# Four-layer conditional transformer block: the glu product, some layer-norm scalings and residual sums on GpSimd, and gates broadcast by transfers

### What does this kernel compute?

```python
# layer 0: masked self attention with rotary positions, cross attention, gelu MLP; each sum gated
x = x + g_msa * self_attn(ln(x) * (1 + sc) + sh)
x = x + g_x * cross_attn(ln(x) * (1 + sc) + sh, ctx)
x = x + g_mlp * mlp(ln(x) * (1 + sc) + sh)
# layer 1: window attention, cross attention over the 16 best keys, swiglu
x = x + g_msa * window_attn(...)
top_s, top_i = top_k(scores, 16); attn = softmax(top_s)      # "top-16"
x = x + g_mca * (attn @ v_of(top_i) @ w_co + b_co)
u = h @ w_m1 + b_m1; a, b = split(u)
x = x + g_mlp * ((silu(a) * b) @ w_m2 + b_m2)
# layer 2: cross attention
x = x + (cross(ada_ln(x), ada_ln(ctx)) @ Wp + bp)
# layer 3: self attention, cross attention, gelu MLP
```

### What does the change do?

The eight gates were spread over the partitions by a VectorE product (`diag`), a TensorE product with ones and a ScalarE copy each; now one transpose and one copy give them as 32 rows, which one transfer writes to memory and eight transfers read back to all partitions. In phase 5 the second half of the swiglu goes through `a_bank`, ScalarE adds its bias into a two-deep buffer `UB`, and GpSimd multiplies. GpSimd also does the layer-norm scaling of phases 5 and 6, and the residual sums of phase 5, whose gated term VectorE leaves in `TMPX`. `UB` and `TMPX` lie in tiles that only the masked attention used.

```diff
+POOL_NORM, POOL_SUM, POOL_REST = (5, 6), (5,), ()
-GATE_AT = [4, 10, 12, 16, 20, 24, 28, 36]
+AT_GATE_ROWS, AT_GATES = 4, 8
...
 # TensorE
-            pe.wait_ge(xn_ready, LN_NTH[p, s] + 1)
+            pe.wait_ge(xn_ready[LN_NTH[p, s] % 2], LN_NTH[p, s] // 2 + 1)
...
-                    pe.matmul(d_bank[i % 3][:, :], wt(w1, NT + c), h_of(p, s), start=True, stop=True
-                              ).then_inc(d_filled, 1)
+                pe.matmul(a_bank[i % 4][:, :], wt(w1, c), h_of(p, s), start=True, stop=True).then_inc(a_filled, 1)
...
                 if glu:
-                    pe.wait_ge(d_drained, D_OF["up", p, s, NT - 1] + 1)
+                    pe.wait_ge(glu_done, NT * (s + 1))
...
-                for n, g in enumerate(GATE_AT):
-                    if q == g + 1:
-                        pe.wait_ge(set_dve, DVES[f"diag{n}"])
-                        i = a_new(("gate", n))
-                        pe.matmul(a_bank[i % 4][:, :], ONES[:, :], DIAG[:, n % 2, :, :].rearrange("p a b -> p (a b)"),
-                                  start=True, stop=True).then_inc(a_filled, 1)
+                if q == AT_GATE_ROWS:
+                    pe.transpose(a_bank[i % 4][0:len(GATES) * B, 0:C], GCOL[:, :, :].rearrange("c n b -> c (n b)"),
+                                 IDF[:, :]).then_inc(a_filled, 1)
 # ScalarE
+            def second_half(p, s):
+                for c in range(NT):
+                    i = a_next(("up", p, s, NT + c))
+                    since(act, glu_done, NT * s + c - 1)
+                    act.wait_ge(a_filled, i + 1)
+                    act.activation(UB[:, c % 2, :], a_bank[i % 4][:, :], ACT_ID, bias=col(PHASES[p]["mlp"][1], NT + c)
+                                   ).then_inc(a_drained, 1)
 # VectorE
 def post(p, s):
+                elif p in POOL_SUM:
+                    dve.wait_ge(gate_loaded[gate], 16)
+                    since(dve, x_added, SUM_NTH[p, s, "post"])
+                    dve.tensor_tensor(TMPX[:, :, :], ps, GATE[:, gate, s, :][:, None, :].broadcast_to([PT, NT, C]),
+                                      ALU.mult).then_inc(d_drained, 1)
 def stats(p, s):
+                if p in POOL_SUM:
+                    dve.wait_ge(x_added, SUM_NTH[p, s, "post"] + 1)
+                elif (p - 1, s, 1) in SUM_NTH:
+                    dve.wait_ge(x_added, SUM_NTH[p - 1, s, 1] + 1)
-                    dve.scalar_tensor_tensor(out=UT[:, c, :], in0=d_bank[i % 3][:, :], scalar=col(b1, NT + c),
-                                             in1=UT[:, c, :], op0=ALU.add, op1=ALU.mult).then_inc(d_drained, 1)
 def mlp_add(p, s, half):
+                if p in POOL_SUM:
+                    dve.wait_ge(x_added, SUM_NTH[p, s, half])
+                    dve.tensor_tensor(TMPX[:, w, :], ps, GATE[:, gate, s, :][:, None, :].broadcast_to([PT, 2, C]),
+                                      ALU.mult).then_inc(d_drained, 1)
+                    return
-            def diag(n):
-                dve.tensor_tensor(DIAG[:, n % 2, :, :], IDF[:, None, :].broadcast_to([C, B, C]),
-                                  GCOL[:, n, :][:, :, None].broadcast_to([C, B, C]), ALU.mult).then_inc(set_dve, 1)
 # GpSimd
+            def normalise(p, s):
+                pool.wait_ge(rstd_ready, i + 1)
+                for t in range(NT):
+                    mm = pool.tensor_scalar(XN[:, j, t, :], X[:, s, t, :], MV[:, j, t, 0:1], RSTD[:, j, t:t + 1],
+                                            ALU.subtract, ALU.mult)
+                mm.then_inc(xn_ready[j], 1)
 def job(q):
+                    if p in POOL_NORM:
+                        normalise(p, s)
+                for p, s in at(POST, q - 2):
+                    if p in POOL_SUM:
+                        pool.wait_ge(d_drained, D_OF["post", p, s] + 1)
+                        pool.tensor_tensor(X[:, s, :, :], TMPX[:, :, :], X[:, s, :, :], ALU.add).then_inc(x_added, 1)
+                for half, steps in ((0, 5), (1, 7)):
+                    for p, s in at(MLP, q - steps):
+                        if p in POOL_SUM:
+                            pool.wait_ge(d_drained, D_OF["down", p, s, half] + 1)
+                            pool.tensor_tensor(X[:, s, w, :], TMPX[:, w, :], X[:, s, w, :], ALU.add
+                                               ).then_inc(x_added, 1)
+                for p, s in at(MLP, q - 2):
+                    if PHASES[p]["mlp"][5]:
+                        for c in range(NT):
+                            pool.wait_ge(a_drained, A_OF["up", p, s, NT + c] + 1)
+                            pool.tensor_tensor(UT[:, c, :], UT[:, c, :], UB[:, c % 2, :], ALU.mult
+                                               ).then_inc(glu_done, 1)
 # transfers
+                if q == AT_GATE_ROWS:
+                    sp.wait_ge(a_drained, A_OF["gates",] + 1)
+                    sp.dma_start(g_scr, GROW[:, :]).then_inc(gate_rows, 16)
+                n = q - AT_GATES
+                if 0 <= n < len(GATES):
+                    sp.wait_ge(gate_rows, 16)
+                    sp.dma_start(GATE[:, n, :, :], g_scr[n * B:(n + 1) * B, :][None, :, :].broadcast_to([PT, B, C])
+                                 ).then_inc(gate_loaded[n], 16)
```

More of the change, by code:

```diff
@@ L196 @@
          for side in range(2 if PHASES[p].get("kv") else 1)}
+SUMS = {(p, s, "post"): POST[p, s] + 2 for p, s in POST if p in POOL_SUM}
+SUMS |= {(p, s, half): MLP[p, s] + (5 + 2 * half if PHASES[p]["mlp"][5] else 3 + 2 * half)
+         for p, s in MLP if p in POOL_SUM for half in range(2)}
+SUM_NTH = {e: i for i, e in enumerate(sorted(SUMS, key=lambda e: (SUMS[e], ("post", 0, 1).index(e[2]))))}
 SIDE_NTH = {e: i for i, e in enumerate(in_order(SIDES))}
@@ L255 @@
          (AT_BIAS, "bias"), (CTN_AT - 3, "cstat"), (CTN_AT, "ctxn")]
-STEPS += [(g, f"diag{n}") for n, g in enumerate(GATE_AT)]
 STEPS += [(c + 1, f"rest_{l}") for l, c in enumerate(CTX_AT)] + [(c + 3, f"part3_{l}") for l, c in enumerate(CTX_AT)]
 DVES = {name: i + 1 for i, (_, name) in enumerate(sorted(STEPS, key=lambda e: e[0]))}
-FILLS = {name: i + 1 for i, name in enumerate(("BRAW", "V", "MP", "ONES", "VC", "HALF"))}
+FILLS = {name: i + 1 for i, name in enumerate(("BRAW", "V", "MP", "VC", "HALF"))}
 PROJ_OF = {PHASES[p]["att"]: p for p in range(len(PHASES)) if "att" in PHASES[p]}
@@ L278, in build @@
         c_scr = nc.dram_tensor("c_scr", (len(CONTEXT), E2, G, E2, D, ROWS8, B * LC), bf16, kind="Internal").ap()
+        g_scr = nc.dram_tensor("g_scr", (len(GATES) * B, C), f32, kind="Internal").ap()
         fixed = fixed_in.bitcast(bf16)
@@ L289, in build @@
         BIAS3 = sb("BIAS3", [PT, C], bf16)
-        ONES = sb("ONES", [PT, PT])
+        GROW = sb("GROW", [len(GATES) * B, C])
         GCOL = sb("GCOL", [C, len(GATES), B])
@@ L339, in build @@
         MODS = sb("MODS", [C, N_ADA, B])
+        UB = MASKX[:, :, :].rearrange("p t k -> p (t k)").bitcast(f32).rearrange("p (i k) -> p i k", i=2)
+        TMPX = JUNK[:, :, :].rearrange("p i k -> p (i k)").bitcast(f32).rearrange("p (t c) -> p t c", t=NT)
         PF = P[:, :, :, :].rearrange("p a b c -> p (a b c)")
@@ L348, in build @@
         TKF = TK[:, :, :, :].rearrange("p a b c -> p (a b c)")
-        DIAG = TKF[:, 0:2 * B * C].rearrange("p (n b c) -> p n b c", n=2, b=B)
         MKU = TKF[0:2, 2 * B * C:2 * B * C + LC].bitcast(u8)
@@ L391, in build @@
             sem(n) for n in ("filled", "cond_exp", "set_dve", "dve_step", "pool_step"))
-        ctx_part2 = sem("ctx_part2")
+        ctx_part2, gate_rows = sem("ctx_part2"), sem("gate_rows")
+        gate_loaded = [sem(f"gate_loaded{n}") for n in range(len(GATES))]
         ctx_k_dma = [sem(f"ctx_k_dma{l}") for l in range(len(CONTEXT))]
@@ L401, in build @@
         stats_ready, rstd_ready, ctx_rstd = sem("stats_ready"), sem("rstd_ready"), sem("ctx_rstd")
-        xn_ready, q_roped, roped_part1, rest1, part2, part3 = (
-            sem(n) for n in ("xn_ready", "q_roped", "roped_part1", "rest1", "part2", "part3"))
+        xn_ready = [sem(f"xn_ready{b}") for b in range(2)]
+        glu_done, x_added = sem("glu_done"), sem("x_added")
+        q_roped, roped_part1, rest1, part2, part3 = (
+            sem(n) for n in ("q_roped", "roped_part1", "rest1", "part2", "part3"))
         mlp_added = [sem(f"mlp_added{s}") for s in range(B)]
@@ L647, in project_v, with up @@
                 mm.then_inc(a_filled, 1)
-            def up(p, s, c, ring):
+            def up(p, s, c):
                 w1 = PHASES[p]["mlp"][0]
@@ L652, in up @@
                 pe.wait_ge(a_drained, A_OF["xn", p, s] + 1)
[L653 to L660, removed]
-                    pe.matmul(d_bank[i % 3][:, :], wt(w1, NT + c), h_of(p, s), start=True, stop=True
-                              ).then_inc(d_filled, 1)
+                i = a_new(("up", p, s, c))
+                since(pe, a_drained, i - 3)
+                pe.matmul(a_bank[i % 4][:, :], wt(w1, c), h_of(p, s), start=True, stop=True).then_inc(a_filled, 1)
             def down(p, s, half):
@@ L745, in setup @@
```

(85 more changed lines are left out.)

### Where does the old version spend its time?

How to read it: one execution, slowest core, us unless ns; L and a number is a source line. 1 busy time by engine, 2 the same in 40 slices (tenths; PEclk the granted TensorE clock), 3 DMA queues, 4 the chain that set the end, 5 groups by cost and what they waited for, 6 DMA issues and landing times.

```text
span 1195.0 us, 24482 instructions
## 1 busy us (share of the span) xinstructions
PE 1023.5 (86%) x8244; PEld 462.5 (39%) x8244; DVE 912.5 (76%) x3563; ACT 747.8 (63%) x1364; POOL 187.1 (16%) x380
## 2 busy tenths in 40 slices
PE   4989999999989989866677777998899999889996
PEld 2433333323344566533334434554322222224543
DVE  4888897887356678699999998666789989856532
ACT  1166667776868888632323344668569788787772
POOL 2000010000011112133333333111000000011100
PEclk9689999999989999977658687999879999999997
DMA  5735422130221344501010010213322121112100
GB/s 153 235 86 154 133 72 79 53 109 19 72 72 50 123 155 130 163 16 63 28 45 19 1 63 2 83 63 125 107 92 85 56 80 38 64 62 81 45 10 18
DMA packets 83958, 92.72 MB, mean 78 GB/s; under 512 B 5820, under 2 KB 73595, under 8 KB 83707
## 3 DMA queue, kind: packets, MB, share of 16 engines
q1 hardware_dynamic: 83547, 90.64, 24.5%
q10 hardware_dynamic: 288, 0.52, 0.3%
HBM read 55.94 MB, written 38.19 MB: 79 GB/s over the span
## 4 chain that ended last, share of the span: by engine, by line
PE 51%; DVE 33%; ACT 8%; issue 5%; POOL 1%; DMA 1%; POOLq 0%; SPq 0%; DVEq 0%; ACTq 0%
PE o_bank L553 11%; PE d_bank L457 7%; DVE V L1049 5%; DVE TK L1085 4%; DVE TK L1080 4%; PE a_bank L515 4%; ACT P L820 3%; PE a_bank L506 3%; DVE V L1070 3%; PE d_bank L678 3%; PE d_bank L563 3%; DVE V8B L1075 3%; DVE XN L1152 3%; DVE STAT L1139 2%; PE a_bank L656 2%
## 5 line engine op out<-in xcount | busy, mean ns | idle before, releaser
L820 ACT ACTIVATE P<-a_bank 128x512 f32<-128x512 f32 (+1 forms) x832 | 446.2, 599 | 264.7 <-PE a_bank L531 91.1
L1046 DVE CUSTOM_DVE_ANT_0 JUNK<-d_bank,SHARE 128x512 bf16<-128x512 f32 x256 | 163.3, 685 | 27.1 <-PE d_bank L457 21.1
L457 PE MATMUL d_bank<-KS,QS 64*128 64x512 bf16 x512 | 151.2, 409 | 26.2 <-DVE V L1049 16.3
L1049 DVE TENSOR_REDUCE V<-d_bank 128x1 f32<-128x512 f32 x256 | 159.7, 681 | 15.2 <-PE d_bank L457 14.7
L553 PE MATMUL o_bank<-P,V 128*9 128x512 f32 (+1 forms) x1536 | 153.5, 496 | 0.2 <-ACT OTS L835 0.2
L1409 POOL CAST MP<-V 128x16 bf16<-128x16 f32 x112 | 32.7, 292 | 671.7 <-DVE V L1046 217.4
L1055 DVE TENSOR_REDUCE V<-d_bank 128x4 f32<-128x308 f32 x192 | 82.3, 470 | 56.9 <-PE d_bank L466 56.6
L506 PE MATMUL a_bank<-QS,KS 64*128 64x512 bf16 x512 | 121.9, 385 | 3.2 <-ACT P L820 2.6
L466 PE MATMUL d_bank<-KC,QS 64*128 64x77 bf16 x1024 | 58.8, 209 | 54.4 <-DVE TK L1080 39.5
L457 PEld LDWEIGHTS d_bank<-KS,QS 64*128 64x128 bf16 x512 | 36.2, 94 | 170.2 <-DVE V L1049 70.4
L466 PEld LDWEIGHTS d_bank<-KC,QS 64*128 64x128 bf16 x1024 | 36.0, 101 | 131.8 <-issue 70.2
(11 more groups left out here) (158 smaller groups left out, 1717.0 us busy)
## 6 DMA issues: line engine op xcount, KB each, us to landing
QS<-q_scr SPq DMA_DIRECT2D x112, 256.0 KB, 3.3
q_scr<-PARTS SPq DMA_DIRECT2D x28, 384.0 KB, 2.4
KS<-k_scr SPq DMA_DIRECT2D x32, 256.0 KB, 3.8
q_scr<-PARTS SPq DMA_DIRECT2D x28, 256.0 KB, 3.0
KS<-kw_scr SPq DMA_DIRECT2D x16, 256.0 KB, 4.3
q_scr<-PARTS SPq DMA_DIRECT2D x28, 128.0 KB, 3.1
k_scr<-PARTS SPq DMA_DIRECT2D x8, 384.0 KB, 3.2
W<-in_wts SPq DMA_DIRECT2D x8, 320.0 KB, 5.7
```

The lines of the kernel that those rows point to most:

```text
L457: mm = pe.matmul(o[:, :], query_of(n, h)[:, qt * PT:qt * PT + PT], key_of(n, h), start=True, stop=True)
L820: act.activation(P[0:KP, i % 2, h, :], a_bank[t % 4][0:KP, :], ACT_EXP, scale=SCALE).then_inc(a_drained, 1)
L1046: mm = dve.tensor_tensor_reduce(JUNK[:, c % 2, :], ps[:, :], MASKN[:, qt, :], 1.0, LOW, ALU.add, ALU.max, o)
L1049: mm = dve.tensor_reduce(o, ps[:, :], AX.X, ALU.max)
```

### How fast was the old version?

| | us |
|---|---|
| median of 3 runs | 1197.24 |
| the profiled execution: its own time / its span | 1196.76 / 1195.0 |
| busy in the span: PE, DVE, ACT, POOL | 1023.5 (86%), 912.5 (76%), 747.8 (63%), 187.1 (16%) |
| shares of the chain that ended last | PE 51%, DVE 33%, ACT 8%, issue 5%, POOL 1% |
| ScalarE's eight copies of the gates, first and last start | 87.5 and 225.3 |

### What happened to the run time?

Run time went up by 0.53%.

| | before | after |
|---|---|---|
| median, 20 runs each | 1193.05 | 1199.51 |
| ratio, 95% interval | | 1.0053 [1.0037, 1.0068] |
| profiled execution: span | 1195.0 | 1200.4 |

The kernel became slower by half a per cent, though both stretches that were to gain did gain. Each profile is of one execution: that of before took 1196.76 us, that of after 1202.26, 3 to 4 us over their medians. The page after, sections 1 and 4: VectorE lost 31 us of work, GpSimd took up 55, and its share of the chain went from 1% to 6%.

The account below looks back on a forecast made before the run. TensorE was taken to bound the gates' spreading and VectorE the top-16 search. From 1197 us, less 7 for the gates, less 4 for the search, plus 1 for the last two samples, came 1187 us, range 1172 to 1201.

Parts of the forecast that it names:

- TensorE is the limit while the gates are spread: Gate spreading, 87 to 225 us: TensorE busy 118.74 of 120 us; eight 512-column products leave it, gaining about 7 us.
- VectorE is the limit in the top-16 search: Top-16 stretch, about 508 to 732 us: VectorE busy 59.59 of 60 us, loses about 14 us of work.
- waits for GpSimd's sums: Top-16 stretch: layer-norm statistics wait for a running mark and GpSimd's sum, some 1.5 us five times, about 7.
- the product's hold on the marks: Top-16 stretch: glu products hold GpSimd some 6 us, delaying marks; VectorE may stop at its three-chunk limit, 2 us a sample.
- The strongest way to slower: GpSimd's two-input operations take 3 us each; each glu stops marks and ScalarE's ring for 12 us; time near 1212 us.
- the 1.5 to 1.7 estimated from the mark: GpSimd's 512-column product: 1.5 to 1.7 us, estimated by the rate of its 308-column mark, 1.02 us.
- The last two samples cost 0 to 3 us: Last two samples, where TensorE already waits on the chain of products: the detour through ScalarE and GpSimd costs 0 to 3.

### Why was the prediction wrong?

The main cause of the slowdown is the layer-norm scalings of samples 2 and 3 on GpSimd. With the gates' transfers and these scalings as the only changes the kernel took 1202.9 us, with the gates' transfers alone 1190.8; with these scalings alone taken back from the whole change it took 1186.7 instead of 1199.5. 12 to 13 us, both ways, which is more than the 6.5 that the change lost in all. The 1199.5 us lie within the range that was given, but a kernel faster by 10 us was forecast and it became slower.

- *TensorE is the limit while the gates are spread, and gains 7 us there.* The masked attention's last maximum came at 288.4 us instead of 293.9, so 5.5 in the trace, and in every kernel with the new gates it lay between 287.9 and 288.5. Of the whole time, the kernel with the gates' transfers alone took 0.9986 [0.9962, 1.0009]: a gain that the runs don't resolve.
- *VectorE is the limit in the top-16 search; 14 us leave it, 7 come back as waits for GpSimd's sums and 4 by the product's hold on the marks, 3 to 5 stay.* The size came out, in part by luck. From first to last MAX8 the search went from 217.3 to 211.5 us, 5.8, though two traces of the same search differ by 2.5. In it VectorE's busy time fell from 212.2 to 199.7 us, so 12.5 left. The waits for the sums are there: 3.6 us for those of 512 columns and 3.2 for those of 256, together 6.8. The 4 us for the marks are not: in the search VectorE waits for no mark. And 14 less 7 less 4 is 3, the low end of what was to stay. With the product as the only work moved beside the gates the kernel took 1183.8 us, 7.0 less than with the gates alone; only a part of that lies in stretches that the product touches.
- *The strongest way to slower is a product of 512 columns that takes GpSimd 3 us, and 1212 us in all.* It took 1.27 us, less also than the 1.5 to 1.7 estimated from the mark. This fear did not come true, and the slowdown has another cause.
- *The last two samples cost 0 to 3 us.* This step failed. From the last MAX8 to the first maximum of the next self attention, 119.4 us became 136.3: 16.9. Only the product's detour was priced there, and its price fits: with the product alone moved this stretch grew by 2.7 us over the gates alone. The scalings were counted as work taken off VectorE beside the search, and nowhere as work put on GpSimd behind it. There VectorE was no limit, and the samples' series of sum, statistics, root, scaling and turn was. With the scalings of the last two samples as the only work moved, their four sets took 13.0 us on GpSimd where VectorE had taken 4.6, and this stretch grew by 13.4 us over the gates alone, 12.0 of them in three pieces behind a scaling: 5.6, 3.2 and 3.2. In the first piece 3.0 us are TensorE's wait for the split of the next items' maxima, which stands behind the scaling in GpSimd's queue. The other 2.6 are the same matmuls behind that wait at a granted clock of 0.54, most of them at 1.2 GHz, where they had run at 1.00, or 2.4 GHz. How the other two pieces divide stays open. Over the whole stretch TensorE waited 9.4 us for the split in three waits, where it had waited 0.4.

Without that loss the change gives about the gain that was forecast: the kernel whose last two samples stay on VectorE altogether took 1181.0 us, 0.9923 [0.9893, 0.9953] of before; 1187 of 1197, or 0.992, had been forecast.

### What carries over to other kernels?

Price moved work twice: what the old engine is spared where it is the limit, and what the new engine adds where it isn't; in a pipeline the last samples' copies of a step often run after the stage that wanted the relief. Here the same scaling on GpSimd cost nothing that shows for the first two samples (1186.7 us with it, 1187.4 without) and 12 us for the last two. A step that sits in a series of dependent steps should go to the engine that finishes it soonest, and an in-order queue that also feeds TensorE lends its delay to work that has nothing to do with the step: here 9.4 us of TensorE's waits where there had been 0.4.

### What did the runs show of the hardware?

GpSimd's time didn't go by columns alone. The top-16 mark of 308 columns against a constant took 1.02 us, a scaling of 128 columns with two operands per partition 0.80, a two-input product of 512 columns 1.27. A piece of a scaling took 2.2 times VectorE's time (0.80 against 0.37), the two-input sum of 512 columns 1.8 times (1.265 against 0.692). For the latter the Trainium skill, GPSIMD Engine Reference, section 3.1 (Elementwise — side-by-side cycle accounting), gives a ratio of 1.96 for an add of 2048 columns; this trace agrees roughly, at a quarter of the length.

Behind a wait of 3.1 us, which the kernel with the gates' transfers alone does not have there, TensorE's granted clock was lower: the same 39 matmuls took 6.1 us at 0.54, and 3.6 at 1.00 without that wait. Just before it the last eight matmuls (L546) had taken 0.64 us in both kernels.
